# Tiles kept in SBUF across three stage borders of a decoder layer, and the norm's scale moved into a lift

### Which function is being tuned?

```python
x = _layernorm(x + attn(x, Wq, bq, Wk, bk, Wv, bv, Wo, bo))        # 32 heads of 32
x = _layernorm(x + xattn(x, pos, ...))                             # below
x = _layernorm(x + ffn(x, w_gate, s_gate, w_up, s_up, w_down, s_down))

def layer_forward(h, pos, ...):                                    # xattn, H = 256, C = 4, 16 heads of 16
    qkv_in = rat_read(h, attn_read_w, g, b, 3)      # einsum, norm over 256, times g plus b
    attn_out = attention(qkv_in, qkv_w, pos)        # q, k, v, rope on q and k, causal softmax
    h = rat_write(h, attn_out, ...)                 # gated update of the residual
    mlp_in = rat_read(h, mlp_read_w, g, b, 2)
    mlp_out = silu(gate) * up                       # weights are ctx
    return rat_write(h, mlp_out, ...)
```

### Which lines change?

- Self-attention to cross read: buffers that both stages share (class NextRead). While the last group of heads runs, five of the eight chunks of Wo and tile 0 of x are loaded; when the first half of the last group is stored, tile 0 of o is loaded. The stage's end no longer waits for the store of the second half.
- Cross read to cross-attention: the first two of four head groups (near) stay in SBUF, and so do all values v; the other two (far) still go through DRAM. The stage's end no longer waits for its stores. q is written as one tile with high and low parts on alternating rows.
- Cross-attention to cross write: y stays in SBUF, and all inputs of cross write are loaded during the attention.
- Between the attentions: gamma and beta, until now two GpSimd operations on yn, become scale and bias of ScalarE's lift of the turned tile, one instruction for each of six chunks. The turn of yn stands ahead of the read matmuls. In the last steps, in which no tile is projected any more, x1 is turned into the projection's free PSUM tile.

The core of the diff:

```diff
 def self_attention
-        wraw = sb("wraw", [P, 3, D + 4], F32)
+        wraw = kept.raw
...
+                def last_group(g, r):
+                    sp.wait_ge(w_split, 3 * SELF_GROUPS)
+                    for c in range(kept.RAW):
+                        sp.dma_start(kept.raw_of(c), X["wo"][:, c, :]).then_inc(next_loaded, 16)
+                    sp.dma_start(kept.x, X["x"][0]).then_inc(next_loaded, 16)
+                    for half in range(2):
+                        at = slice(half * SEQ, (half + 1) * SEQ)
+                        for out, parts, dst, stored in ((A.out_hi, oh, scratch["o_hi"], stored_hi),
+                                                        (A.out_lo, ol, scratch["o_lo"], stored_lo)):
+                            sp.wait_ge(out, UNITS * g + QB * (half + 1))
+                            stand(sp, sp_waits_met)
+                            sp.dma_start(dst[g][:, at], parts[r][:, at].bitcast(F32)
+                                         ).then_inc(kept.o_landed if half else stored[r], 16)
+                        if half == 0:
+                            sp.wait_ge(stored_hi[r], 16 * SELF_GROUPS // 2 + 16)
+                            sp.wait_ge(stored_lo[r], 16 * SELF_GROUPS // 2 + 16)
+                            for dst, src in ((kept.oh, scratch["o_hi"]), (kept.ol, scratch["o_lo"])):
+                                sp.dma_start(dst.bitcast(F32), src.rearrange("g p t -> p g t")[:, :, 0:P]
+                                             ).then_inc(next_loaded, 16)
...
 def cross_read, sync
-                load_wo(0)
-                load(0, 0)
-                for c in range(1, KC):
-                    if c >= RAW:
-                        sp.wait_ge(wo_lo, c - RAW + 1)
-                    load_wo(c)
+                for c in range(RAW, KC):
+                    sp.wait_ge(wo_lo, c - RAW + 1)
+                    sp.dma_start(kept.raw_of(c), X["wo"][:, c, :]).then_inc(wo_loaded[c - RAW], 16)
...
-                for j in range(2):
-                    sp.wait_ge(x1_stored[j], 16 * NT // 2)
-                    sp.wait_ge(v_stored[j], 16 * NT // 2 + 16)
-                    sp.wait_ge(qk_stored[j], 32 * NT // 2 + 32)
 cross_read, tensor
+                    if active(1) and not active(0):
+                        turn_x1(s, r, spare)
...
+                    if active(2):
+                        if active(0):
+                            pe.wait_ge(E["x1_lifted"], s - 1 + 1)
+                        elif active(3):
+                            pe.wait_ge(qk_lo_ready, s)
+                        pe.wait_ge(E["yn_normed"], s - 2 + 1)
+                        for c in range(6):
+                            last = pe.transpose(T[:, c, :], yn[r % 2][:, c * P:(c + 1) * P], C.ident[:, :])
+                        last.then_inc(E["yn_turned"], 1)
 cross_read, scalar
-                        act.mul(qk_hi[j][:, 0:4, :], T[:, 0:4, :], 0.25)
-                        act.copy(qk_hi[j][:, 4:8, :], T[:, 4:8, :]).then_inc(E["qk_hi_ready"], 1)
+                        act.activation(q_signed[:, :, :], T[:, 0:4, :], ACT.Identity, scale=sign[:, 0:1])
+                        act.copy(H.kh[:, :, at], T[:, 4:4 + NEAR, :])
+                        act.copy(far["kh"][j][:, :, :], T[:, 4 + NEAR:8, :]).then_inc(E["qk_hi_ready"], 1)
...
-                        act.copy(ynt[r % 2][:, :, :], T[:, 0:6, :]).then_inc(E["yn_lifted"], 1)
+                        for c in range(6):
+                            last = act.activation(ynt[r % 2][:, c, :], T[:, c, :], ACT.Identity,
+                                                  scale=gamma_beta[:, 0, c:c + 1], bias=gamma_beta[:, 1, c:c + 1])
+                        last.then_inc(E["yn_lifted"], 1)
 cross_read, vector
-                        dve.scalar_tensor_tensor(qk_lo[j][:, 0:4, :], T[:, 0:4, :], 0.25,
-                                                 qk_hi[j][:, 0:4, :].bitcast(F32), ALU.mult, ALU.subtract)
-                        dve.tensor_tensor(qk_lo[j][:, 4:8, :], T[:, 4:8, :], qk_hi[j][:, 4:8, :].bitcast(F32),
-                                          ALU.subtract).then_inc(qk_lo_ready, 1)
+                        dve.tensor_tensor(H.kl[:, :, at], T[:, 4:4 + NEAR, :], H.kh[:, :, at].bitcast(F32),
+                                          ALU.subtract)
+                        dve.tensor_tensor(far["kl"][j][:, :, :], T[:, 4 + NEAR:8, :],
+                                          far["kh"][j][:, :, :].bitcast(F32), ALU.subtract)
+                        dve.scalar_tensor_tensor(far["q"][j][:, :, :], T[:, NEAR:4, :], parity[:, 1:2],
+                                                 q_signed[:, NEAR:4, :].bitcast(F32), ALU.mult, ALU.add)
+                        dve.scalar_tensor_tensor(H.q[:, :, at], T[:, 0:NEAR, :], parity[:, 1:2],
+                                                 q_signed[:, 0:NEAR, :].bitcast(F32), ALU.mult, ALU.add
+                                                 ).then_inc(qk_lo_ready, 1)
 cross_read, gpsimd
-                        pool.wait_ge(E["yn_normed"], t + 1)
-                        pool.tensor_tensor(yn[j][:, :], yn[j][:, :], gamma[:, :], ALU.mult).then_inc(E["yn_scaled"], 1)
-                        pool.wait_ge(E["yn_scaled"], t + 1)
-                        pool.tensor_tensor(yn[j][:, :], yn[j][:, :], beta[:, :], ALU.add).then_inc(E["yn_ready"], 1)
 cross_attention, sync
+                for x in H.qk_landed:
+                    sp.wait_ge(x, 48 * NT // 2 + 48)
+                for n in range(X_GROUPS - H.NEAR):
+                    for dst, src in ((far[n].q, scratch["q"][n]), (far[n].kh, scratch["k"][0, n]),
+                                     (far[n].kl, scratch["k"][1, n])):
+                        sp.dma_start(dst[:, :].bitcast(F32), src).then_inc(far_loaded[n], 16)
+                for x in H.x1_landed:
+                    sp.wait_ge(x, 16 * NT // 2)
+                loads = [(W.read_w[:, :, :], X["read2"]), (W.norm_w[:, :, :, :], X["gb2"]),
+                         (W.ctx_w[:, :, :, :], X["ctx"])]
...
+                for dst, src in loads:
+                    sp.dma_start(dst, src).then_inc(write_loaded, 16)
+                sp.wait_ge(write_loaded, 16 * len(loads))
 cross_write, tensor
-                    pe.wait_ge(w_loaded[w], 16 * 3)
                     if w == 0:
-                        pe.wait_ge(y_loaded[p], 16)
                         y = y_t[:, :, p * PT:(p + 1) * PT]
```

More of the change, by code:

```diff
@@ L537, with __init__, raw_of, tile @@
 SPLIT_STEP = tuple(PLAN.index(("product", 3 + n, PIECES[3 + n] - 1, PIECES[3 + n])) for n in range(3))
-def self_attention(nc, mem, sem, C, X, scratch, rope):
+class NextRead:
+    RAW = 5
+    def __init__(self, sb, keep_sem):
+        self.raw = sb("raw_weights", [P, self.RAW, D + 4], F32)
+        self.first = Heads(qh=sb("qh0", [P, TOK], F32R), ql=sb("ql0", [P, TOK], F32R), kh=None, kl=None,
+                           v=sb("v0", [P, NT, P], F32))
+        self.o_landed = keep_sem("o_landed")
+    def raw_of(self, c):
+        return self.raw[:, c % self.RAW, 0:D]
+    def tile(self, c):
+        return self.raw[:, c, 0:D]
+    @property
+    def oh(self):
+        return self.first.qh[:, :].rearrange("p (c t) -> p c t", c=KC)
+    @property
+    def ol(self):
+        return self.first.ql[:, :].rearrange("p (c t) -> p c t", c=KC)
+    @property
+    def x(self):
+        return self.first.v[:, :, :].rearrange("p t n -> p (t n)")
+class ReadHeads:
+    NEAR = 2
+    def __init__(self, sb, keep_sem):
+        self.q, self.kh, self.kl = (sb(f"near_{n}", [P, self.NEAR, TOK], F32R) for n in ("q", "kh", "kl"))
+        self.v = sb("v_all", [P, NT, 16, 32], F32)
+        self.qk_landed = [keep_sem(f"qk_landed{j}") for j in range(2)]
+        self.x1_landed = [keep_sem(f"x1_landed{j}") for j in range(2)]
+    def values(self, g):
+        return self.v[:, :, 4 * g:4 * g + 4, :].rearrange("p t h n -> p t (h n)")
+class WriteInputs:
+    def __init__(self, sb):
+        self.y = sb("y_all", [P, X_GROUPS, TOK], F32)
+        self.wod = (sb("wod1", [P, 4, HID + AB + DR], F32), sb("wod2", [P, 8, HID + AB + DR], F32))
+        self.wab_b = (sb("wab_b1", [1, AB], F32), sb("wab_b2", [1, AB], F32))
+        self.du = (sb("du1", [DR + 1, HID], F32), sb("du2", [DR + 1, HID], F32))
+        self.read_w = sb("read_w2", [P, KC, 64], F32)
+        self.ctx_w = sb("ctx_w", [P, 2, 2, D], F32)
+        self.norm_w = sb("gamma_beta2", [P, 2, 2, 2], F32)
+        self.x1 = [sb(f"x1_pair{p}", [P, 2, D], F32) for p in range(NT // 2)]
+def self_attention(nc, mem, sem, C, X, scratch, rope, kept):
     scale = (D // 32) ** -0.5
@@ L552, in self_attention @@
         bias = sb("bias", [P, 3], F32)
-        sets = [Heads(qh=sb(f"qh{r}", [P, TOK], F32R), ql=sb(f"ql{r}", [P, TOK], F32R),
+        sets = [Heads(qh=kept.first.qh if r == 0 else sb("qh1", [P, TOK], F32R),
+                      ql=kept.first.ql if r == 0 else sb("ql1", [P, TOK], F32R),
```

(122 more changed lines are left out.)

179 lines of the change are left out of this document (73 added, 106 removed).

### What does the profiler show before the change?

The page is one execution under the profiler, slowest core; times in us unless marked ns, Lnnn a source line. Parts: engine busy times, 40 slices in busy tenths (PEclk is TensorE's granted clock), DMA queues, the critical chain, the costliest instruction groups (busy, mean ns, idle before and its releaser), DMA issues. The chain is left out here.

```text
span 1702.6 us, 26002 instructions
## 1 busy us (share of the span) xinstructions
PE 1470.7 (86%) x8930; PEld 1118.1 (66%) x8930; DVE 1034.7 (61%) x2252; ACT 657.7 (39%) x1560; POOL 391.2 (23%) x511
## 2 busy tenths in 40 slices
PE   6999999999975989558867879738999999999994
PEld 4777777777753877435544656516777777777773
DVE  4555555555553466348848577566776666666667
ACT  4555556455531111136635565524222222222212
POOL 2453555445331444213310100100000000000004
PEclk9999999999956999569987989868999999999997
DMA  4110111010007553231235201014221221222107
GB/s 173 38 63 2 64 65 51 14 63 26 26 22 235 180 160 129 75 124 64 76 116 181 50 26 25 25 49 149 76 73 57 68 72 57 69 74 74 62 2 198
DMA packets 72988, 134.05 MB, mean 79 GB/s; under 512 B 7318, under 2 KB 46248, under 8 KB 72104
## 3 DMA queue, kind: packets, MB, share of 16 engines
q1 hardware_dynamic: 71144, 124.15, 21.9%
q0 software_dynamic: 1728, 8.39, 2.5%
HBM read 94.78 MB, written 33.55 MB: 75 GB/s over the span
## 5 line engine op out<-in xcount | busy, mean ns | idle before, releaser
L1925 PE MATMUL ffn_GU<-x2h,ffn_hi 128*128 128x512 f32 x704 | 277.7, 394 | 3.6 <-issue 3.6
L1925 PE MATMUL ffn_GU<-x2l,ffn_hi 128*128 128x512 f32 x704 | 275.2, 391 | 0.0
L357 POOL TENSOR_TENSOR sa_probs<-sa_probs,sa_inverse 128x128 f32<-128x128 f32 (+3 forms) x256 | 176.8, 720 | 219.1 <-DVE sa_inverse L309 218.2
L667 PE MATMUL sa_projected<-xh,wh 128*128 128x512 f32 x384 | 161.4, 420 | 17.5 <-DVE xl L781 12.2
L2034 ACT ACTIVATE ffn_gate<-ffn_GU,ffn_scales 128x512 f32<-128x512 f32 x44 | 30.3, 689 | 346.1 <-PE ffn_GU L1925 346.1
L240 ACT ACTIVATE sa_probs<-sa_S,sa_shift 128x128 f32<-128x128 f32 (+3 forms) x256 | 131.9, 524 | 67.6 <-DVE sa_shift L250 67.1
L667 PE MATMUL sa_projected<-xl,wh 128*128 128x512 f32 x384 | 155.1, 404 | 0.0
L667 PE MATMUL sa_projected<-xh,wl 128*128 128x512 f32 x384 | 154.9, 403 | 0.0
L1941 PE MATMUL Y<-ffn_hi,ffn_hh 128*128 128x512 f32 x352 | 144.3, 410 | 11.5 <-DVE ffn_raw L2155 3.9
L1925 PEld LDWEIGHTS ffn_GU<-x2h,ffn_hi 128*128 128x128 f32 x704 | 132.6, 188 | 32.0 <-issue 3.9
L1925 PEld LDWEIGHTS ffn_GU<-x2l,ffn_hi 128*128 128x128 f32 x704 | 132.6, 188 | 27.4
(11 more groups left out here) (243 smaller groups left out, 2935.1 us busy)
## 6 DMA issues: line engine op xcount, KB each, us to landing
ffn_raw<-in_ffn SPq DMA_DIRECT2D x66, 512.0 KB, 3.7
wraw<-in_wqkv SPq DMA_DIRECT2D x24, 512.5 KB, 4.4
scratch_o_hi<-oh SPq DMA_DIRECT2D x8, 512.0 KB, 2.9
scratch_o_lo<-ol SPq DMA_DIRECT2D x8, 512.0 KB, 4.0
woraw<-in_wo SPq DMA_DIRECT2D x8, 512.0 KB, 5.8
oh_t<-scratch_o_hi SPq DMA_DIRECT2D x8, 512.0 KB, 4.7
ol_t<-scratch_o_lo SPq DMA_DIRECT2D x8, 512.0 KB, 6.0
x_t<-in_x SPq DMA_DIRECT2D x8, 512.0 KB, 6.5
```

Of the source, the lines that this page charges most:

```text
L357: last = pool.tensor_tensor(p, p, A.inverse[:, u % RING, j:j + 1].broadcast_to((P, n)), ALU.mult)
L667: last = pe.matmul(bank[:, :], w[:, m, c, :], x[:, c, at], start=(k == 0), stop=(k == len(terms) - 1), skip_group_check=True)
L1925: last = pe.matmul(bank, w[s][m][:, c * P:(c + 1) * P], x[:, c, at], start=(n == 0), stop=(n == len(terms) - 1))
```

### How long did it take before?

| what | value |
|---|---|
| time, median of 3 | 1700.84 us (1699.94 to 1708.0) |
| profiled execution | 1704.4 us, span 1702.6 us |
| TensorE matmul busy (PE) | 1470.7 us, 86% |
| TensorE weight load (PEld) | 1118.1 us, 66% |
| VectorE (DVE) | 1034.7 us, 61% |
| ScalarE (ACT) | 657.7 us, 39% |
| GpSimd (POOL) | 391.2 us, 23% |
| DMA | 134.05 MB, 79 GB/s over the span |

### What was predicted before the run?

TensorE was taken to set the time, standing still at three borders for data written out and read back. Savings of 14 + 10 + 4.5 + 4.5 + 5 = 38 us gave 1663 us, range 1648 to 1679.

### Did it help?

Change in run time: -2.7%.

| kernel | median us (lowest to highest) | ratio to before, 95% interval |
|---|---|---|
| before | 1701.47 (1699.94 to 1708.0) | 1 |
| changed | 1656.18 (1654.41 to 1659.02) | 0.9728 [0.9704, 0.9752] |

The change takes 45.3 us off. Its profiled execution took 1659.02 us, with a span of 1656.3 us; DMA moves 116.48 MB instead of 134.05 MB.

The account below looks back on a forecast made before the run.

Parts of the forecast that it names:

- First border: Self-attention to cross read: early loads of five Wo chunks, first o tile and x bring the second tile 14 us earlier.
- Second border: Cross read to cross-attention: store and reload of two heads leave the path; 16.9 us wait becomes about 7, 10 off.
- Third border: Cross-attention to cross write: barrier and a memset stay; the 10.5 us wait becomes 6, so 4.5 us off.
- Pipeline: Between the attentions: 4.5 us from most of a 7.1 us wait less 2.5 us, plus 5 us at the end.
- lift, order and spare tile: Between the attentions: turned tile's lift hides behind read matmuls, most of 7.1 us goes; free PSUM bank 2.58, last steps perhaps 3.
- the eviction of the heads in seven instructions instead of four: Between the attentions: its 2.58 us chain hardly fits behind twelve matmuls of 0.23 us, so 2.5 us is given back.
- The spare tile: Last steps between the attentions: a free PSUM bank saves the 2.58 us wait at the end.
- The strongest way to the other side: Longer ScalarE and VectorE eviction outgrows matmuls in all eight steps, clock stays low after borders: 1712 us; slower has chance 0.03.

### Why was the prediction right, and where its terms were off?

The kernel became 45.3 us faster (1701.5 to 1656.2 us, ratio 0.9728 [0.9704, 0.9752]); the forecast was 1663 us with a range of 1648 to 1679. The main cause is the one it named: at three stage borders TensorE stood still while a tile went out to DRAM and came back, and while weights arrived that could have come earlier. The three borders, the first tile included, are 34.1 us shorter (14.1, 11.3 and 8.7), the pipeline between the attentions 8.8. These four stretches give 42.9 us, for which the forecast had 38; another 3.4 us by which the profiled spans differ belong to none of its terms. With one border put back alone, the kernel took 1663.5, 1664.7 and 1664.2 us, 7.4 to 8.5 us more each, and the difference lay in that border's own stretch.

- **First border, forecast 14 us, measured 14.1: right in size by luck, since its reason holds for half of it.** The prediction put all of it down to loads that arrive during the last group. Loaded behind the barrier again, border and first tile cost only 7.7 us more; the other 6.3 us came back when the chunks of Wo also passed through three buffers instead of five, and the stretch was then 42.5 us, as before (42.6). The second half is the deeper ring, undone in this order; how much the ring would be worth with the early loads in place was not run. The 7.7 us are net of 3 us that a memset costs (below): with the early loads TensorE waits for a split of Wo that stands behind that memset, with the loads behind the barrier it waits longer for the tile of the self-attention's output (13.4 us).
- **Second border, forecast 10 us, measured 11.3.** The wait of 16.9 us became 4.8, not 7: 2.8 us of eviction and 2.0 from its end to the first scores. With the wait for the stores and for one load of three tiles put back, at unchanged traffic, the stretch went from 6.7 to 16.0 us.
- **Third border, forecast 4.5 us, measured 8.7: the term that was mis-sized.** The prediction let barrier and memset keep 6 of the 10.5 us; they keep 1.8. A barrier that dear can be read from the kernel before only if the 3.6 us from the last store's issue (877.86) to the next stage's first instruction (881.46) are counted as barrier:

```profile
877.86 0.33 SPq L1186 DMA_DIRECT2D scratch_y<-y_t  x1
881.46 0.37 SPq L1316 DMA_DIRECT2D y_all<-scratch_y  x1
```

Most of that is the store: where a stage has nothing to store, the next one starts 0.8 us after its last instruction. With y through DRAM and the loads back in their old place the stretch was 10.8 us instead of 2.9.

- **Pipeline, forecast 9.5 us, measured 8.8: right in size, again by luck.** The forecast was some 12 us gained by lift, order and spare tile, less 2.5 us for the eviction of the heads in seven instructions instead of four. Most of the 7.1 us for which TensorE waits for the lift was to go; 5.6 us stayed. The spare tile was to save a wait of 2.6 us for the eviction at the end; it takes that wait off the turn of x1, but the turn of yn in the same step then waits 2.9 us for the same eviction, and all waits for the eviction together grew from 5.1 to 6.8 us. What shrank most is a wait that the forecast did not name, the one for the rotated heads, from 15.8 to 10.6 us: VectorE's last two additions of the rotation took 3.42 us while GpSimd worked on gamma and beta, and take 1.29 us now that it does not. The matmuls are busy for 2.8 us less, at a granted clock of 0.94 where it was 0.90. With gamma and beta back on GpSimd, the turn behind the read products and no spare tile, the additions took 3.42 us again and the pipeline 177.4 us instead of 164.9; what each of the three is worth was not run. The 177.4 us are 3.7 us above the 173.7 us of before: the waits for the longer eviction are 1.8 us more, the matmul time 2.1 us more, and that the second follows from the first is not shown.
- **The strongest way to the other side** was an eviction chain that grows by several us in each of eight steps under a clock that stays low. The eviction adds a wait of 0.2 to 0.3 us in four of the middle steps (TensorE's wait for near_q in the changed kernel) and 1.7 us in all. The granted clock in the first tile is 0.81 where it was 0.67, with the matmuls busy for 15.5 us instead of 18.0; in the first 19 us of the cross-attention it is 0.64, as before.
- **A cost that nothing in the forecast held:** 3 us at the first border, in which VectorE's small operation stands behind GpSimd's memset. With the memset later the operation took 0.17 us instead of 3.08, and the profiled border and first tile were 3.0 us shorter.
- **Not explained:** the self-attention is 3.0 us and the cross-attention 2.2 us shorter, the end 1.8 us longer. These are not shown to belong to the change. Over all profiles of changed kernels the self-attention took 500.3 to 503.3 us, also where its loads and stores were those of before. The cross-attention took between 133.4 and 136.2 us in them; before, the granted clock fell to 0.74 in one 20 us stretch of it and was 1.00 in the same place after. Single executions of the kernel before lay between 1696.1 and 1708.4 us.

### What carries over to other kernels?

At a stage border, look at what ends the first wait of the next stage: where it is a DMA of data that the stage before has just stored, keeping one or two tiles in SBUF so that the next stage can begin removes store and load, and the rest can follow while it runs. Loading the next stage's weights early and giving them more buffers are two separate gains: undone one after the other, each took back about half of the first border's gain, and only that showed it. Don't book the time from a store to the next stage as the cost of a barrier; where no store was waited for, the next stage began 0.8 to 1.5 us after the last operation or DMA issue. When work moves from one engine to another, look also at what the engine that it leaves no longer disturbs: here that was VectorE's rotation, 2.1 us shorter in six of eight steps, which took 4.1 us off TensorE's waits, while the wait for the lift, for which the work was moved, gave 1.5 us.

### What did the runs show of the hardware?

- A VectorE tensor_scalar of 128 x 2 elements, both operands in SBUF, took 3.08 us while a GpSimd memset of 128 x 4096 ran, ending with it, and 0.17 us without the overlap; the tensor_reduce ahead of it took 0.29 us in both cases, also under the memset. The Trainium skill, page "SBUF — State Buffer", section "Who interferes with whom", says that VectorE and GpSimd share a port pair as an exclusive lock, that tensor_scalar can enter a mode that needs it and tensor_reduce on this chip cannot, and that the one who comes second waits for the whole instruction. The trace agrees as far as it reaches: tensor_scalar was held until the memset's end and tensor_reduce was not held; ports and modes do not show in it.
- Two VectorE tensor_tensors, each of 128 x 512 float32 from two tiles in SBUF, took 3.42 us together while GpSimd's tensor_tensors of 128 x 768 on yn ran, and 1.29 us without, in the same kernel. Beside GpSimd's memset, which only writes, VectorE's tensor_tensors for the split of Wo were not slower: five took 5.77 us with the memset beside the first three, and 5.76 us without.
- A border without a store cost 0.8 us from VectorE's last instruction to the next stage's first one (838.33 to 839.12), clearing of semaphores included. At the other two borders of the changed kernel, where stores were issued but not waited for, the next stage began 1.1 and 1.5 us after the end of the last issue. With a store waited for it was 3.5 us from the store's issue.
